# First attention of an eight-stage kernel: value products in two halves, score products in pairs

**Profiler page.** How to read it: one execution, slowest core, us unless ns; L and a number is a source line. 1 busy time by engine, 2 the same in 40 slices (tenths; PEclk the granted TensorE clock), 3 DMA queues, 4 the chain that set the end, 5 groups by cost and what they waited for, 6 DMA issues and landing times. The chain is left out here.

```text
span 3675.9 us, 73769 instructions
## 1 busy us (share of the span) xinstructions
PE 2978.4 (81%) x23331; PEld 2170.1 (59%) x23363; DVE 2097.6 (57%) x4949; ACT 1508.6 (41%) x3303; POOL 672.7 (18%) x674
## 2 busy tenths in 40 slices
PE   1999999998688466289976657968639999999999
PEld 0333333333576333166654546747539999999999
DVE  7888888885463388741165441173555555555554
ACT  0677777777322233133323324513333333333332
POOL 3112121200001266430031051065310000000000
PEclk9999999999899799669988578988879999999999
DMA  6133333321601100031113013431130000000000
GB/s 183 33 91 97 94 95 99 90 59 31 188 0 37 32 21 20 12 135 44 55 45 123 1 75 119 132 91 55 44 103 1 6 6 6 1 4 6 6 6 6
DMA packets 220430, 206.69 MB, mean 56 GB/s; under 512 B 44227, under 2 KB 200544, under 8 KB 220278
## 3 DMA queue, kind: packets, MB, share of 16 engines
q1 hardware_dynamic: 211062, 179.57, 16.5%
q0 software_dynamic: 9216, 25.12, 2.0%
HBM read 130.17 MB, written 79.04 MB: 57 GB/s over the span
## 5 line engine op out<-in xcount | busy, mean ns | idle before, releaser
L676 DVE TENSOR_REDUCE l0a_mx<-l0a_ps_a 128x4 f32<-128x1024 f32 x512 | 599.4, 1218 | 128.8 <-PE l0a_ps_a L556 117.3
L643 ACT ACTIVATE l0a_pr<-l0a_ps_e 128x512 f32<-128x512 f32 x1024 | 581.1, 597 | 210.8 <-PE l0a_ps_e L566 199.9
L566 PE MATMUL l0a_ps_e<-l0a_q,l0a_k 128*128 128x256 bf16 x2048 | 397.5, 279 | 38.0 <-ACT l0a_pr L643 13.6
L3326 DVE SCALAR_TENSOR_TENSOR l3f_sg<-l3f_sg,l3f_wt,l3f_ps_u 128x96 f32<-128x96 f32 x1024 | 253.1, 309 | 304.6 <-ACT l3f_sg L918 304.6
L918 ACT ACTIVATE l3f_sg<-l3f_ps_g 128x384 f32<-128x384 f32 x256 | 125.8, 491 | 569.5 <-PE l3f_ps_u L831 569.1
L831 PE MATMUL l3f_ps_g<-l3e_gate,l3f_xt 128*128 128x384 f32 x1536 | 316.7, 341 | 0.0
L831 PE MATMUL l3f_ps_u<-l3e_up,l3f_xt 128*128 128x384 f32 x1536 | 309.7, 336 | 0.0
L831 PE MATMUL l3f_ps_y<-l3e_down,l3f_ht 128*128 128x256 f32 x1536 | 306.2, 295 | 1.6 <-DVEq L983 1.6
L566 PEld LDWEIGHTS l0a_ps_e<-l0a_q,l0a_k 128*128 128x128 bf16 x2048 | 121.2, 97 | 299.5 <-ACT l0a_pr L643 230.7
L581 PE MATMUL l0a_ps_o<-l0a_pr,l0a_v 128*20 128x256 f32 x4096 | 272.3, 384 | 0.0
L831 PEld LDWEIGHTS l3f_ps_u<-l3e_up,l3f_xt 128*128 128x128 f32 x1536 | 271.5, 188 | 0.0
(11 more groups left out here) (535 smaller groups left out, 5321.5 us busy)
## 6 DMA issues: line engine op xcount, KB each, us to landing
l0a_q<-l0a_qs SPq DMA_DIRECT2D x128, 96.0 KB
l0a_k<-l0a_ks SPq DMA_DIRECT2D x128, 96.0 KB
slots_in<-zero SPq DMA_DIRECT2D x1, 10240.0 KB, 32.8
l2e_xi<-slots_in SPq DMA_DIRECT2D x80, 128.0 KB, 2.1
slots_out<-l2e_yo SPq DMA_DIRECT2D x80, 128.0 KB, 1.7
l3w_raw<-l_grouped SPq DMA_DIRECT2D x16, 384.0 KB, 3.8
wbuf<-in_L_ffn_W_dram SPq DMA_DIRECT2D x4, 1408.0 KB, 12.8
l0a_o_rows<-l0a_raw SPq DMA_DIRECT2D x128, 40.0 KB
```

Of the source, the lines that this page charges most:

```text
L566: ins = nc.tensor.matmul(ps_e[g % 2][:, c, :], k_sb[s][:, g, i, c * P:(c + 1) * P], q_sb[s][:, i, :], start=True, stop=True)
L643: nc.scalar.activation(pr[(i % 2) * G + g][:], ps_e[g % 2][:], ACT.Exp).then_inc(e_done, 1)
L676: nc.vector.tensor_reduce(mx[:, :, 2 * gp:2 * gp + 2, i].rearrange("p c g -> p g c"), ps_a[gp][:], AX.X, ALU.max).then_inc(a_free, 1)
L3326: c.step(nc.vector.scalar_tensor_tensor(h[:, cols], sg[:, cols], w.wt[u][:, k:k + 1], ps[:, cols], ALU.mult, ALU.mult))
```

**Starting point.**

- time, median of 3 (range): 3682.72 us (3679.06 to 3684.33)
- profiled execution, its own time: 3677.59 us
- its span in the trace: 3675.9 us
- TensorE matmul busy, whole span: 2978.4 us (81%)
- VectorE / ScalarE busy, whole span: 2097.6 us (57%) / 1508.6 us (41%)
- from 500 to 700 us: TensorE / VectorE / ScalarE busy: 190.22 / 170.37 / 148.77 us of 200
- granted TensorE clock from 100 to 900 us: 1.00
- maxima of one pass, L676: x512, 1218 ns each
- exponential of one head, L643: x1024, 597 ns each

**Task.**

```python
x = x + _L0_xattn_ref(_layernorm(x, axis=-1), ctx_2048)

def _L0_xattn_ref(qkv, y):
    N_HEADS = 16
    bs, width, length = qkv.shape          # 64, 64, 256
    ch = width // N_HEADS                  # 4
    q = qkv.reshape(bs * N_HEADS, ch, length)
    k = v = y.reshape(bs * N_HEADS, ch, -1)
    scale = 1.0 / math.sqrt(math.sqrt(ch))
    weight = jnp.einsum('bct,bcs->bts', q * scale, k * scale)
    weight = jax.nn.softmax(weight.astype(jnp.float32), axis=-1).astype(weight.dtype)
    a = jnp.einsum('bts,bcs->bct', weight, v)
    return a.reshape(bs, -1, length)
```

**Modification.** Only the order of TensorE's instructions in the first attention changes. `pass_a` of heads 0 and 1 moves from behind the first `pass_e` to behind the second, that of heads 2 and 3 from behind the third to behind the fourth. The two halves of the values of the step before, which stood together at the end of a step, stand apart: half 0 behind the first `pass_a`, half 1 behind the second. A step is then e, e, a, half 0, e, e, a, half 1. No instruction is added or removed, and no wait changes its value.

```diff
-                def values_of_head_before(t, i):
+                def values_of_head_before(t, i, c):
                     n = I * t + i - 1
                     if n >= 0:
-                        for c in range(2):
-                            values(n // I, n // I % 2, n % I, c)
+                        values(n // I, n // I % 2, n % I, c)
...
                         for g in range(G):
                             pass_e(t, r, s, i, g)
-                            if g % 2 == 0 and t + AHEAD < NT:
+                            if g % 2 == 1 and t + AHEAD < NT:
                                 pass_a(t + AHEAD, (t + AHEAD) // QUAD, (t + AHEAD) % QUAD, i, g // 2)
-                            if g == G - 1:
-                                values_of_head_before(t, i)
+                            if g % 2 == 1:
+                                values_of_head_before(t, i, g // 2)
...
-                values_of_head_before(NT, 0)
+                for c in range(2):
+                    values_of_head_before(NT, 0, c)
```

**Forecast.** TensorE's order was taken to pace the first attention: 1.4 us saved per tile, less 0.35 for the accumulator copy and perhaps 0.5 for VectorE, net about 0.5, 17 us in all, giving 3666 us, range 3645 to 3688.

**After the run.** Faster: a run takes 0.7% less time than it did.

| | before | after |
|---|---|---|
| time, median | 3680.89 us (3679.05 to 3684.33) | 3655.91 us (3651.76 to 3659.22) |
| ratio | | 0.993, 95% interval 0.9913 to 0.9948 |
| span of the profiled execution | 3675.9 us | 3656.7 us |
| last copy of the accumulator begins | 928.2 us | 905.8 us |
| granted clock, 110 to 850 us | 1.00 | 0.97 |

The changed kernel is 25 us faster, 0.7%. The forecast was 3666 us.

The account below looks back on a forecast made before the run.

Parts of the forecast that it names:

- no work is removed and only the wait is at stake: First attention, plain step: no instruction removed, again six changes of kind, TensorE's own work near 2.84 us; ScalarE wait about 0.27.
- the loop with ScalarE: First attention, score products waiting for exponentials: two halves take 2.92 us instead of 3.11, saving 0.18 per plain step, 1.4 per tile.
- the copy of the accumulator: Step 1 of a tile: first value half waits for ScalarE's copy, step stretches by 0.7 us, before 0.33; 0.35 lost.
- what VectorE costs: First attention, each tile: VectorE has less idle time for reciprocal and small operations; TensorE waits perhaps 0.5 us more.

**Why the prediction was right, with two terms that were off and nearly cancelled.**

**The main cause.** The kernel became 25 us faster (3680.9 to 3655.9 us, ratio 0.9913 to 0.9948) because TensorE no longer waits for ScalarE between the score products of the first attention: a plain step fell from 3.11 to 2.85 us. It takes both parts of the change. With the score products paired but the values undivided the kernel took 3721.5 us (step 3.27 us, the second pair waits for both exponentials of the first); with the values divided but the maxima passes left in place it took 3678.9 us, no difference (step 3.06 us, no wait, but eight changes of kind instead of six). Together they keep six changes and put 0.9 us of other work between two pairs.

**Right: that no work is removed and only the wait is at stake.** The forecast said that TensorE's own work stays at 2.84 us a step, with 0.11 us for each change of kind. The rows after show 2.85 with no wait left.

**Off: the loop with ScalarE.** The forecast took 1.17 us for two exponentials and so kept a wait of 0.09 us a step: 2.92 us. But that 1.17 was half of a row of four, 2.33 us, in which some of the exponentials had been waiting for their scores. In the changed kernel a pair takes 1.08 us from the first's start to the second's end, with 0.6 us for the second alone, so the second starts 0.49 after the first. The pair's first score is followed by its exponential after 0.43 us, and 0.06 us lie between an exponential's end and the product that waits for it. The second product of the next pair is then free 0.43 + 1.08 + 0.06 = 1.57 us after the first of this pair, and TensorE arrives there at 1.42 + 0.22 = 1.64. The saving is 0.26 us a step instead of 0.18: about 0.6 us a tile more than forecast.

**Right in kind, somewhat small: the copy of the accumulator.** ScalarE copies the accumulator out before the first value half of a tile may write it; waiting for that made the step 0.81 us longer, forecast 0.7, against 0.33 before. What is given back is 0.48 us a tile, not 0.35.

**Off: what VectorE costs.** The forecast gave 0.5 us a tile to VectorE's smaller idle time, with no sum behind it, and nothing to GpSimd or to a loss of clock. The runs showed two terms. The first is VectorE's own work, and it cost less: with GpSimd's long operations kept away from VectorE's small ones and the order on TensorE unchanged, a tile took 24.02 us, and with the same edit in the kernel before 25.48, so the new order saves 1.46 us a tile. Eight steps at 0.26 less the copy's 0.48 would be 1.60, which leaves about 0.14 for VectorE. The second is a collision that the forecast did not have: beside GpSimd's long operations VectorE's small ones take 1.0 us instead of about 0.2, TensorE waits for the maxima (30.7 us in all, 8.6 before), and six of these waits came with a stretch at half clock, in all 18.7 us of clock not granted. It made a tile 0.90 us longer (24.92 against 24.02), where it had cost 0.09 before (25.57 against 25.48). Not every wait in those 30.7 us is lost time: 14.5 us of them stay when the collision is gone, most in the half step that waits for the copy anyway.

**The collision in the whole kernel.** With GpSimd's pieces kept apart the changed kernel took 3630.1 us (ratio 0.9851 to 0.9883 to the kernel before), 26 us less than the change alone. The same edit in the kernel before gave 3676.4 us, no measurable difference. So the new order alone is worth about 46 us (3676.4 to 3630.1), and about half of that was taken back: 26 us under the new order, against about 3 under the old (3679.1 to 3676.4, measured side by side), which cannot be told from nothing.

**The sum.** Forecast 0.5 us a tile net, measured 0.65 (25.57 to 24.92 us): 2.08 (eight steps at 0.26) for the wait that went, less 0.48 for the copy, 0.14 for VectorE and 0.81 for what the collision costs more than before. The main reason was right. That the time came so near 3666 is luck: without the collision, which the forecast did not see, the kernel takes 3630.1 us, below the lower end of the range, 3645.

**What the misses have in common.** Durations were taken from rows at their old spacing: two exponentials from some that had waited, and VectorE's small operations without a look at their longest. The kernel before already had these at 1 us beside GpSimd, where the slack still swallowed nearly all of it.

**What to carry to other kernels.**

Between two uses of a double buffer put work of another kind that is about as long as the consumer's two operations, and group equal kinds, so that changes of kind do not grow in number; each half of that alone was worthless or harmful here. Before the slack of a helper engine is used up, look for its operations whose longest duration is several times the median, and for what runs beside them: they cost next to nothing as long as there was slack, and about half of the gain once it was gone. When a change to a tight loop gives less than its plain step says, compare the granted clock in short stretches.

**What the runs showed of the hardware.**

VectorE's copy from SBUF to SBUF (128x2, float32) and its operation with two SBUF inputs (128x64) took 0.98 and 1.03 us beside a GpSimd operation in SBUF, and 0.17 and 0.23 us otherwise; they ended with GpSimd's instruction, at 538.42 for 538.39 and at 539.58 for 539.50. A tensor_scalar was held in the same way (1.06 us at 477.80 us in the run with the keys' split moved, and six times in the changed kernel, up to 1.08), where it mostly ran in 0.2; the aggregation of statistics (0.17 us) and the maxima out of PSUM were not held. The Trainium skill, in "SBUF — State Buffer", section "Who interferes with whom", says that VectorE and GpSimd share a pair of ports as an exclusive lock held for the whole instruction, which copies and tensor_scalar need in two-port modes, and operations with two SBUF inputs beside a GpSimd operation that reads SBUF. By that rule the second to issue waits for the end of the first, and the trace agrees: all 21 held operations of the changed kernel's first attention end within 0.1 us after GpSimd's.

In the changed kernel the granted clock fell to the lower of its two levels, 1.2 GHz, six times around a wait of TensorE in an otherwise dense stretch: at all five waits of 1.87 to 1.93 us, and at one of 1.59 us. It was back at 1.00 in the stretch from 548 us, where TensorE had resumed at 541.2. At the four other waits of 1.52 to 1.54 us and the six of 1.28 or 1.29 us it did not fall. In the run with the keys' split moved it fell at one wait of 1.57 us, at two of the four of 1.50 to 1.52 us and at two of the six of 1.27 to 1.29 us. No wait of 0.8 us (before) or 0.9 us (with GpSimd's pieces apart) brought a fall. So the length of the wait alone does not decide; what does was not tried. The Trainium skill, in "TensorE: Matmul & The Clock Gate", section "HAM oscillation — how this bites in real kernels", describes a kernel that falls back to the lower clock in every round behind waits for DMA of about 3 to 5 us. Here shorter waits were enough, and the clock came back and fell at least once in each round of four tiles from 220 to 660 us.
